# Attention kernel: row maxima by halves of the queries, and where the turn and the sums are done

## The diff under test

The maxima are taken and turned by halves of the queries, 16 items each, two turns a quad. A turn takes a slot in the rotation of the three score banks: TensorE turns between score 2 and score 3 of the fifth unit of a half, ScalarE copies the result to SBUF, and GpSimd does the split in four operations. The maxima run 24 items ahead of the scores. Query tiles are loaded in halves (37 DMAs a quad instead of 25), placements are 12 a quad instead of 6 (of 8 rows each instead of 16), and the expert weights are loaded after the second placement instead of before the first. ScalarE copies a sum out between exponentials 1 and 2 of the unit, where it did so after exponential 3.

```diff
-EXPS = 4 * UNITS
-EBANK = tuple(e % 3 for e in range(EXPS - 1)) + (1,)
+HALF = ITEMS // 2
+TURN_UNIT = (HALF - AHEAD) // 2
+FIRST_TURN = 1
+SLOTS = 4 * UNITS + 2
...
+    for n in range(len(Q_PART)):
+        for grp in range(2):
+            dst = slice(grp * GROUP + n * HD, grp * GROUP + (n + 1) * HD)
+            rows = lambda parts, part: parts[part, p].rearrange("(j g) d t -> g d j t", g=2)[grp]
+            sp.dma_start(g["ks"][r][dst], rows(g["kd"], K_PART[n])).then_inc(g["loaded"][r], 16)
+            for h in range(2):
+                sp.dma_start(g["qs"][r][dst, h], rows(g["qd"], Q_PART[n])[:, :, h * BLK:(h + 1) * BLK]).then_inc(g["loaded"][r], 16)
+    sp.dma_start(g["vs"][r][:], g["vd"][p]).then_inc(g["loaded"][r], 16)
...
+        def slot_of(q, u, n):
+            h, v = divmod(u, ST)
+            return FIRST_TURN + SLOTS * q + 4 * u + n + h + (4 * v + n > 4 * TURN_UNIT + 2)
+        def turn_slot(m):
+            return 0 if m == 0 else slot_of((m - 1) // 2, (m - 1) % 2 * ST + TURN_UNIT, 2) + 1
+        def item_of(i):
+            q, k = divmod(i, ITEMS)
+            h, k = divmod(k, HALF)
+            grp, j, t = 1 - k % 2, k // ST, k // 2 % TT
+            return q, grp, j, h * TT + t, grp * ST + j * TT + t
...
+            for q in range(1, NBUF):
                 load_quad(sp, g, q, q)
+                if q < 3:
+                    place(q - 1)
             for n in range(NEXP):
                 sp.dma_start(g["w1s"][:, n], g["w1"][n].rearrange("(c p) h -> p c h", p=P)).then_inc(g["w_loaded"], 16)
-            place(0, 1)
-            load_quad(sp, g, 3, 3)
-            def period(p, quad, places, loads):
-                it, r = p
-                if places:
-                    place((r + 1) % NBUF, at(p, 1, 2))
-                store(p, quad(0))
-                if loads:
-                    sp.wait_ge(pv, at(p, UNITS, UNITS) + FREE_P)
-                    load_quad(sp, g, r % NBUF, quad(4))
             for q in range(QUADS):
-                period((0, q), lambda n: q + n, q + 1 < QUADS, q + NBUF < QUADS)
-            sp.wait_ge(ostored, 16 * QUADS + FREE)
+                if q:
+                    store(q - 1)
+                    place(2 * q + 1)
+                    if q + NBUF - 1 < QUADS:
+                        sp.wait_ge(pv, UNITS * q)
+                        load_quad(sp, g, (q - 1) % NBUF, q + NBUF - 1)
+                if q + 1 < QUADS:
+                    place(2 * q + 2)
+            store(QUADS - 1)
...
+            for m in range(TURNS):
+                pool.wait_ge(edone, turn_slot(m) + 1)
+                if m:
+                    pool.wait_ge(mplaced, PLACES * m)
+                pool.tensor_tensor(mparts[:, 0, :], mrow[:], unit[:], ALU.mult).then_inc(mstep, 1)
+                pool.wait_ge(mstep, 3 * m + 2)
+                pool.tensor_tensor(mres[:], mrow[:], mparts[:, 0, :], ALU.subtract).then_inc(mstep, 1)
+                pool.wait_ge(mstep, 3 * m + 3)
+                pool.tensor_tensor(mparts[:, 1, :], mres[:], unit[:], ALU.mult).then_inc(mstep, 1)
+                pool.wait_ge(mstep, 3 * m + 4)
+                pool.tensor_tensor(mparts[:, 2, :], mres[:], mparts[:, 1, :], ALU.subtract).then_inc(msplit, 1)
...
+            def turn(m):
+                if m < TURNS:
+                    pe.wait_ge(mtaken[1], HALF // 2 * (m + 1))
+                e = turn_slot(m)
+                if e > 2:
+                    pe.wait_ge(edone, e - 2)
+                pe.matmul(eps[e % 3][0:HALF, 0:P], negmax[m % 2][:], g["ident"][:], start=True, stop=True).then_inc(escore, 1)
...
+            for w in range(UNITS * QUADS):
+                q, u = divmod(w, UNITS)
+                i = 2 * w + HALF + AHEAD
+                if u % ST == 0:
+                    pe.wait_ge(mplaced, PLACES * (w // ST + 1))
+                score(q, u, 0)
+                max_half(i, 0)
+                score(q, u, 1)
+                max_half(i, 1)
+                if w >= LAG:
+                    product(*divmod(w - LAG, UNITS))
+                score(q, u, 2)
+                max_half(i + 1, 0)
+                if u % ST == TURN_UNIT:
+                    turn(w // ST + 1)
+                score(q, u, 3)
+                max_half(i + 1, 1)
...
-            def turn(buf, uses, p):
-                dve.wait_ge(mscore[buf], uses + 1)
-                dve.tensor_copy(mrow[:], mps[buf][0:32, 0:P]).then_inc(mtaken[buf], 1)
-                dve.wait_ge(mtaken[buf], uses + 1)
-                if p[1] != -1:
-                    dve.wait_ge(mplaced, at(p, PLACES, PLACES))
-                dve.tensor_copy(mparts[:, 0, :], mrow[:]).then_inc(mstep, 1)
-                dve.wait_ge(mstep, at(p, 3, 4))
-                dve.tensor_tensor(mres[:], mrow[:], mparts[:, 0, :], ALU.subtract).then_inc(mstep, 1)
-                dve.wait_ge(mstep, at(p, 3, 5))
-                dve.tensor_copy(mparts[:, 1, :], mres[:]).then_inc(mstep, 1)
-                dve.wait_ge(mstep, at(p, 3, 6))
-                dve.tensor_tensor(mparts[:, 2, :], mres[:], mparts[:, 1, :], ALU.subtract).then_inc(msplit, 1)
...
+            for i in range(QUADS * ITEMS):
+                m, col = i // HALF, item_of(i)[4]
+                dve.wait_ge(mscore[i % 2], i // 2 + 1)
+                if i % HALF == 0 and m > 1:
+                    dve.wait_ge(msplit, m - 1)
+                dve.tensor_reduce(negmax[m % 2][:, col:col + 1], mps[i % 2][:], AX.X, ALU.max, negate=True).then_inc(mtaken[i % 2], 1)
...
+            def turn(m):
+                e = turn_slot(m)
+                act.wait_ge(escore, e + 1)
+                if m:
+                    act.wait_ge(msplit, min(m, TURNS))
+                act.activation(mrow[:], eps[e % 3][0:HALF, 0:P], ACT.Copy).then_inc(edone, 1)
+            def keep(m):
+                q, h = divmod(m, 2)
+                if h == 0 and q:
+                    act.wait_ge(ostored, 16 * q)
+                act.wait_ge(pv, ST * (m + 1))
+                act.activation(oT[:, h * BLK:(h + 1) * BLK], ops[:], ACT.Copy).then_inc(okept, 1)
+            turn(0)
+            for w in range(UNITS * QUADS):
+                q, u = divmod(w, UNITS)
                 for n, f in enumerate(F_ORDER):
-                    act.wait_ge(escore, at(p, EXPS, 4 * u + n + 1))
-                    if n == 0 and not (isinstance(p[0], int) and p == (0, 0) and u < NPROB):
-                        act.wait_ge(pv, at(p, UNITS, u - NPROB + 1) + FREE_P)
-                    act.activation(probs[u % NPROB][:, f, :], eps[EBANK[4 * u + n]][:], ACT.Exp).then_inc(edone, 1)
-            def keep(p, hlf):
-                if hlf == 0:
-                    act.wait_ge(ostored, at(p, 16) + FREE)
-                act.wait_ge(pv, at(p, UNITS, ST * (hlf + 1)) + FREE_P)
-                act.activation(oT[:, hlf * BLK:(hlf + 1) * BLK], ops[:], ACT.Copy).then_inc(okept, 1)
-            def head(p):
-                for u in range(LAG):
-                    exps(p, u)
-            def tail(p):
-                for u in range(LAG, UNITS):
-                    exps(p, u)
-                    if u == ST + LAG - 1:
-                        keep(p, 0)
-            head((0, 0))
-            for q in range(QUADS):
-                p = (0, q)
-                tail(p)
-                if q + 1 < QUADS:
-                    head(after(p))
-                keep(p, 1)
+                    e = slot_of(q, u, n)
+                    if n == 2 and u % ST == LAG - 1 and w > ST:
+                        keep(w // ST - 1)
+                    if n == 3 and u % ST == TURN_UNIT:
+                        turn(w // ST + 1)
+                    act.wait_ge(escore, e + 1)
+                    if n == 0 and w >= NPROB:
+                        act.wait_ge(pv, w - NPROB + 1)
+                    act.activation(probs[w % NPROB][:, f, :], eps[e % 3][:], ACT.Exp).then_inc(edone, 1)
+            keep(TURNS - 1)
```

More of the change, by code:

```diff
@@ L45 @@
 NBUF = 4
-LOAD_INC = 16 * (2 * (len(Q_PART) + len(K_PART)) + 1)
+LOAD_INC = 16 * (2 * (2 * len(Q_PART) + len(K_PART)) + 1)
 UNITS = 2 * ST
 F_ORDER = (0, 2, 1, 3)
-EXPS = 4 * UNITS
-EBANK = tuple(e % 3 for e in range(EXPS - 1)) + (1,)
+HALF = ITEMS // 2
+TURN_UNIT = (HALF - AHEAD) // 2
+FIRST_TURN = 1
+SLOTS = 4 * UNITS + 2
 LAG = 2
@@ L108, in build @@
         with ExitStack() as stacks:
-            qs = [sb(stacks, f"a_q{r}", [P, 2, T], BF16) for r in range(NBUF)]
+            qs = [sb(stacks, f"a_q{r}", [P, 2, 2, BLK], BF16) for r in range(NBUF)]
             ks = [sb(stacks, f"a_k{r}", [P, 2, T], BF16) for r in range(NBUF)]
@@ L482, in attend @@
         probs = [sb(c, f"a_p{r}", [P, 4, BLK]) for r in range(NPROB)]
[L483 to L486, removed]
+        negmax = [sb(c, f"a_negmax{r}", [P, HALF]) for r in range(2)]
+        mrow = sb(c, "a_mrow", [HALF, P])
+        mres = sb(c, "a_mres", [HALF, P])
+        unit = sb(c, "a_unit", [HALF, P])
+        mparts = sb(c, "a_mparts", [HALF, 3, P], BF16)
         oT = sb(c, "a_oT", [P, T])
@@ L496, in attend, with place @@
```

(165 more changed lines are left out.)

## What the kernel has to compute

```python
q = einsum('bte,fe->btf', h, Wq).reshape(B, T, 2*H, hd) * hd ** -0.5     # B 4, T 1024, 2H 32, hd 8
scores = einsum('bhtd,bhsd->bhts', q, k)
attn_w = softmax(scores, axis=-1)
aw = attn_w[:, :, 0] - lam * attn_w[:, :, 1]
attn = einsum('bhts,bhsd->bhtd', aw, v)
```

## Baseline

| | |
|---|---|
| median of 3 runs | 2207.14 us (2204.95 to 2207.24) |
| profiled execution | 2205.69 us, its span 2203.8 us |
| busy in the span | PE 80%, DVE 76%, ACT 61%, POOL 10% |
| row maxima on DVE, 128x1024, x1024 | mean 1217 ns, idle before them 82.6 us |
| exponentials on ACT, 128x512, x2048 | mean 604 ns, idle before them 284.0 us, for PE's scores |
| first maximum, first exponential | 157.09 us, 204.69 us |
| last copy of a sum | 1526.71 us |
| turn: matmul on PE, five DVE operations | 297 ns median; 0.27, 0.22, 0.28, 0.21 and 0.28 us |
| a GpSimd elementwise operation on 128x512 | 1.15 us |
| loading a quad: 25 DMA issues on the SP queue | 8.7 to 10 us |
| granted TensorE clock | 0.50 from 160 to 190 us, 1.00 from 220 to 1520 us |

### Profiler output for the unedited kernel

One profiled execution on the slowest core, in us unless ns is written; L12 is line 12 of the kernel. 1 busy time (PEld: TensorE's weight loads), 2 busy tenths in 40 slices (PEclk: granted clock), 3 DMA queues, 4 the chain that ended last, 5 costly groups with the idle time before them and its releaser, 6 DMA issues. The chain is left out here.

```text
span 2203.8 us, 33093 instructions
## 1 busy us (share of the span) xinstructions
PE 1766.8 (80%) x11218; PEld 725.7 (33%) x11219; DVE 1669.8 (76%) x2264; ACT 1337.9 (61%) x2514; POOL 210.4 (10%) x212
## 2 busy tenths in 40 slices
PE   4878999999999999999999999986665539999910
PEld 2531222222222222222222222221565428888800
DVE  5879999999999999999999999970888632222235
ACT  1432888888888888888888888886222214444400
POOL 3430000000000000000000000000033320000066
PEclk7985999999999999999999999998777569999955
DMA  3663111111112112111112111002644122222255
GB/s 111 233 215 120 30 31 52 37 31 52 37 30 53 36 30 53 36 30 53 36 31 53 36 31 53 16 11 90 229 170 151 63 79 64 64 64 64 64 154 180
DMA packets 123310, 163.73 MB, mean 74 GB/s; under 512 B 26036, under 2 KB 85044, under 8 KB 123192
## 3 DMA queue, kind: packets, MB, share of 16 engines
q1 hardware_dynamic: 112824, 141.21, 20.9%
q0 software_dynamic: 6144, 16.79, 2.2%
q10 hardware_dynamic: 4224, 4.19, 0.5%
HBM read 96.07 MB, written 65.27 MB: 73 GB/s over the span
## 5 line engine op out<-in xcount | busy, mean ns | idle before, releaser
L664 DVE TENSOR_REDUCE a_negmax<-a_mps 128x1 f32<-128x1024 f32 x1024 | 1205.3, 1217 | 82.6 <-PE a_mps L578 67.2
L707 ACT ACTIVATE a_p<-a_eps 128x512 f32<-128x512 f32 x2048 | 1068.6, 604 | 284.0 <-PE a_eps L607 283.7
L578 PE MATMUL a_mps<-a_k,a_q 48*128 48x512 bf16 x2048 | 688.0, 394 | 24.2 <-DVE a_negmax L664 15.4
L607 PE MATMUL a_eps<-a_q,a_k 51*128 51x512 bf16 x2048 | 618.0, 383 | 55.0 <-ACT a_p L707 54.8
L617 PE MATMUL a_ops<-a_p,a_v 128*32 128x512 f32 x4096 | 552.2, 605 | 42.7 <-ACT a_oT L714 42.7
L607 PEld LDWEIGHTS a_eps<-a_q,a_k 51*128 51x128 bf16 x2048 | 154.3, 94 | 689.7 <-ACT a_p L707 640.2
L578 PEld LDWEIGHTS a_mps<-a_k,a_q 48*128 48x128 bf16 x2048 | 150.3, 94 | 214.5 <-DVE a_negmax L664 179.1
L1364 DVE TENSOR_SCALAR e_relu<-e_hps 128x512 f32<-128x512 f32 x73 | 50.5, 691 | 152.3 <-PE e_hps L1294 152.0
L1294 PE MATMUL e_hps<-e_xT,e_w 128*128 128x128 f32 x1168 | 147.8, 280 | 16.5 <-issue 16.1
L1294 PEld LDWEIGHTS e_hps<-e_xT,e_w 128*128 128x128 f32 x1168 | 138.3, 193 | 35.1 <-issue 32.8
L617 PEld LDWEIGHTS a_ops<-a_p,a_v 128*32 128x32 f32 x4096 | 88.2, 108 | 161.6 <-issue 87.2
(11 more groups left out here) (191 smaller groups left out, 1074.0 us busy)
## 6 DMA issues: line engine op xcount, KB each, us to landing
o_quads<-a_oT SPq DMA_DIRECT2D x32, 512.0 KB, 3.2
m_o<-o_quads SPq DMA_DIRECT2D x8, 2048.0 KB, 9.9
a_q<-q_parts SPq DMA_DIRECT2D x384, 32.0 KB
a_k<-k_parts SPq DMA_DIRECT2D x384, 32.0 KB
e_x<-x_rows SPq DMA_DIRECT2D x76, 128.0 KB, 2.1
y_rows<-e_y SPq DMA_DIRECT2D x72, 128.0 KB, 1.7
v_quads<-p_vaug SPq DMA_DIRECT2D x8, 1024.0 KB, 4.9
a_v<-v_quads SPq DMA_DIRECT2D x32, 256.0 KB
```

The lines of the kernel that those rows point to most:

```text
L578: last = pe.matmul(mps[buf][:, hlf * BLK:(hlf + 1) * BLK], qs[r][rows, j, t * P:(t + 1) * P], ks[r][rows, j, hlf * BLK:(hlf + 1) * BLK], s ...
L607: pe.matmul(eps[EBANK[e]][:], ks[r][rows, f // 2, u % ST * P:(u % ST + 1) * P], qs[r][rows, f // 2, u // ST * BLK:(u // ST + 1) * BLK], st ...
L664: dve.tensor_reduce(negmax[par][:, col:col + 1], mps[buf][:], AX.X, ALU.max, negate=True).then_inc(mtaken[buf], 1)
L707: act.activation(probs[u % NPROB][:, f, :], eps[EBANK[4 * u + n]][:], ACT.Exp).then_inc(edone, 1)
```

## Timing with the edit

Run time went down by 2.6%.

| | before | after |
|---|---|---|
| median (lowest to highest), 4 runs each | 2206.83 us (2204.95 to 2207.24) | 2147.64 us (2146.69 to 2156.68) |
| ratio | | 0.9743, 95% interval 0.9716 to 0.9769 |
| span of the profiled execution | 2203.8 us | 2145.9 us |
| first exponential | 204.69 us | 188.98 us |
| last copy of a sum | 1526.71 us | 1469.04 us |

What follows compares the result with a forecast made beforehand. Attention was held by a 2.39 us ScalarE-TensorE loop, VectorE as full. Quads save 50 us and the start 20 less 8, together 62 us; placement waits cost 15 us, giving 2160 us, range 2136 to 2204.

Steps and rivals of the forecast that it cites:

- The pace: Attention, each unit of four exponentials: ScalarE and TensorE make a loop of 2.39 us, VectorE with two maxima just as full.
- The copy of the sum: Attention, twice a quad: taking out the sum falls into ScalarE's 0.33 us wait, costing 0.25 us, not 0.75 us.
- The turn: Attention, twice a quad: a TensorE matmul and a ScalarE copy cost about 0.5 us of the loop; VectorE is freed.
- The small change of a quad: Attention: an unsized rest of the 3.1 us a quad above 38.2 us, beside the turn and two sums.
- The start: Head of attention: first unit 16 maxima and a turn sooner, 20 us, less 8 us for slow TensorE and weight loads.
- The placement: After each turn: 7.5 to 8.5 us of way, scores 7.6 us behind; 0.3 us wait in 64 halves costs 15 us.

## Afterwards

### Why the prediction was right

The main cause: in the attention a unit of four exponentials is held to 2.39 us by a loop of ScalarE and TensorE, with VectorE as full, and what the kernel before put in on top made a quad 41.29 us instead of 16 x 2.39 = 38.24 us. The change takes 1.78 us out of each quad, 41.29 to 39.51 us, 57 us over 32 quads. More than half of that is the copy of the sum moved between two exponentials: put back alone, the kernel took 2179.01 us instead of 2147.64 us; moved alone in the kernel before, it took a quad from 41.29 to 40.25 us. The unbroken rotation of the score banks gave 0.49 us a quad, and taking the turn off VectorE only some 0.3 us: that is the difference between two kernels that both have the banks in unbroken rotation and the old place of the copy, 40.80 us a quad with the turn on VectorE and 40.51 us with it by halves on ScalarE and GpSimd.

- **The pace.** It was said that ScalarE and TensorE make a loop of 2.39 us even without maxima, and that VectorE is just as full. Both held. With the turn's splits put on VectorE instead of GpSimd the kernel took 2199.85 us, 52 us more, for 1.0 us of work in each half. And moving the copy of the sum alone, in which VectorE has no part, cut VectorE's own waits from 82.6 to 50.4 us: it had been waiting for the other two.
- **The copy of the sum** was priced at 0.25 us of the loop instead of 0.75 us, as it falls into ScalarE's wait of 0.33 us. Measured 0.27 us in the changed kernel. The reason given is half of it. The other half is TensorE: before, the first product of each half waited 0.68 us for the bank of the sums, 42.7 us in all, and after the move it waited 0.0 us.
- **The turn** was priced at 0.5 us of the loop, twice a quad. It measured 0.22 + 0.04 = 0.26 us, half of that; by the trace TensorE's part falls where it would have waited for an exponential, and what remains is the length of ScalarE's copy, 0.25 us. This term was mis-sized, to the cautious side.
- **The small change of a quad**, some 0.4 us beside the turn and the sums, was not taken apart, and the forecast for the new quad left it out without a reason. Half a microsecond, 0.49 us, was one score that took a bank out of turn at the edge of two quads. With the banks in unbroken rotation alone, a quad took 40.80 us. So it did go, but by a part of the change that the prediction does not name: this term came out by luck. The quad before is 38.24 + 2 x 0.75 for the sums + 1.02 for the turn (units of 3.15 and 2.65 us) + 0.49 = 41.25 us, and the quad after 38.24 + 2 x (0.27 + 0.26 + 0.11) = 39.52 us. The forecast was 39.7 us and 50 us over 32 quads.
- **The start.** The first unit was to come 20 us sooner, with 8 us taken back. It came 15.7 us sooner. Of the 4.3 us missing, 2.8 us are the first maximum, which started at 159.89 instead of 157.09 us, and that was left out; the load of the first quad, now 37 issues for 25, ended at 142.1 instead of 138.3 us on the queue ahead of the last stores before the attention, but no run took this apart. The weights' loads took back 9.9 us: with them spread over later quads the kernel took 2139.39 us. By the Trainium skill (DMA: Bandwidth & Descriptors, Queues, rings and completion order) each DMA engine takes descriptors in ring order; the trace agrees, since six DMAs of 2 KB behind 4.19 MB of weights made their scores 7.45 us late.
- **The placement** was the risk named: 7.5 to 8.5 us of way against 7.6 us of time, a wait of 0.3 us a half, 15 us in all. The way was 8.4 us (from the score ahead of the turn at 1004.68 us to the waiting score at 1013.09 us), the wait of TensorE 0.37 us, but only 0.11 us of it reached the loop, 7 us in all, as the next score would by the trace have waited for an exponential in any case. Six placements came later still and cost 2.8 us more. With the turn two units sooner both were gone. GpSimd's operations took 0.45 and 0.42 us, against 0.4 us estimated.

In sum: 62 - 15 = 47 us were forecast and 59.2 us measured. The two parts missed in opposite ways. The quads were to give 50 - 15 = 35 us and gave 57.0 us, as the turn and the placement cost less than priced; the start was to give 20 - 8 = 12 us and gave 15.7 - 9.9 = 5.8 us. By the traces 57.0 us over the quads and 15.7 us at the start make 72.7 us, of which the last copy of a sum shows 57.7 us. Of the 15.0 us given back 9.9 us are the weights and 2.8 us the six late placements. The other 2.3 us lie at the two ends, where a quad has less to save than in the middle: the last half takes 17.32 us against 16.39 us before, as the second sum of the last quad is copied at the very end in both kernels.

### What to carry to other kernels

Look for the stretch in which the engine that seems to set the pace is idle: if the others keep their period, as ScalarE did at 2.39 us after the last maximum, there is a second loop, and work taken off the first engine buys less than its length unless that loop is shortened too. Here 1.24 us of turn went off VectorE in each quad, and the quad got some 0.3 us shorter by it. In such a loop, put small work where its engine waits anyway, and where no other engine's queue stands still for its result: the same copy cost 0.75 us behind the last exponential, where TensorE waited 0.68 us for it, and 0.27 us between the second and the third. And a bulk load issued just ahead of a tiny DMA on the critical path delays it by the whole bulk; here spreading the load was worth another 8.3 us.

### What the hardware showed that was not expected

Near the end of the attention, where the maxima are over and TensorE has less to do, its granted clock fell to half while it was still working. With the copy of the sum moved alone, TensorE was busy 3.83 of 5 us at clock 1.00 and then, from 1481 us, at 0.50, the lower of its two levels (1.2 GHz); units went from 2.39 to 3.69 us. With the rotation alone the same happened at 1498 us, with 5.86 of 8 us busy just before. Both times it was 37 us after the last maximum. The profiled execution of the kernel before was busy 18.62 of 24 us in the like stretch and kept 1.00 for 49 us after the last maximum; in the changed kernel only 30 us are left there, all at 1.00. The Trainium skill (TensorE: Matmul & The Clock Gate, What's actually happening) has the clock set by how busy TensorE has been of late; that fits the place, but what told these executions apart was not found. It cost 7.7 and 7.6 us: five units at 1.3 us, and the last product. One kernel's time also moves with the mean clock from run to run by more than that: with the copy moved alone 2173.21 us at 0.914 and 2196.96 us at 0.899, and the kernel before 2204.86 us at 0.915 and 2229.09 us at 0.901. Where in those slower runs the clock was low, no trace shows.

A DMA that places 8 rows took no less time to issue than one that places 16: 4.0 us for six against 3.68 us.
